# Feed-forward stage: both roundings of the product on ScalarE, output matmuls one step later, row quantisation spread, one copy on VectorE, bias rows padded

## The chip, the cores and the metric

The program runs on one core of a Trainium2 chip. The metric is device time in microseconds of one execution, and the figure that is compared is the median of several. The core has five engines that matter here: TensorE (PE in the profile; its weight loads are PEld), VectorE (DVE), ScalarE (ACT), GpSimd (POOL) and SyncE (SP), which only starts transfers. Each engine works through its own list of instructions in order, and semaphores hold an instruction until another engine has done its part.

## The reference

The model has a state-space layer, a feed-forward layer with quantised weights and activations, an attention layer and a routed layer. 16 sequences of 384 tokens pass through, 6144 rows of 512. Only the feed-forward layer is touched; its part of the reference is:

```python
def bit_linear(x, w, b):
    gamma_x = jnp.clip(jnp.max(jnp.abs(x), axis=-1, keepdims=True), 1e-05, None)
    scale_x = 127.0 / gamma_x
    x_dq = jnp.clip(jnp.round(x * scale_x), -128.0, 127.0) / scale_x
    gamma_w = jnp.clip(jnp.mean(jnp.abs(w)), 1e-05, None)
    w_dq = jnp.clip(jnp.round(w / gamma_w), -1.0, 1.0) * gamma_w
    return jnp.einsum('bsd,hd->bsh', x_dq, w_dq) + b
gate = jax.nn.silu(bit_linear(x, gate_w, gate_b))
val = bit_linear(x, val_w, val_b)
return bit_linear(gate * val, out_w, out_b)
...
h = h + _L0_ffn_ref(_layernorm(h, axis=-1), ...)
```

The inner width is 2048. So each row is normalised, rounded to whole numbers by its own maximum, multiplied with two matrices of 512 x 2048, and the product of the two results is again rounded by its own maximum and multiplied with a matrix of 2048 x 512.

## The kernel before

`ffn_phase` does the whole layer between two barriers. It first turns the three weight matrices into whole numbers (`quantise_weights`) and then takes the 6144 rows in 48 tiles of 128 rows (`TILES`). The inner width is cut into four quarters of 512 columns (`NQ`).

The order is written out by hand. Each engine has a function `step(s)`, and `run_tiles` runs it for step 0, 1, 2 and so on, unrolled four times in a hardware loop. `s.t(d)` is the tile number of the step plus d, `s.live(d)` says whether that tile exists, and `s.slot(d)` is its buffer. So in one step an engine works on several tiles: on the step's own tile t, on later ones (t+2, t+3) whose input is prepared, and on the one before, t-1, whose output is finished.

For tile t and each quarter q, TensorE multiplies the transposed row block `xT` with the gate weights (L1245, four matmuls of 512 columns), adds the gate bias with one more matmul (L1246) and multiplies with the value weights (L1251, four matmuls). The bias matmul has only 9 rows: the bias is held in three bf16 parts, and the inverse of the row's scale in three parts too (`gate_bias_parts`, `inv_scale_T`). The results stand in PSUM banks of 512 columns, two for gates and two for values, taken in turn.

ScalarE turns the gate quarter into silu (L1121). VectorE drains the value quarter with its scale and bias (L1205). GpSimd multiplies both (L1085) into `val`, and VectorE takes the maximum of each quarter (L1180). When all four are there, VectorE makes the row's scale `hidden_scale` (L1191 to L1196).

In the next step the product is rounded. ScalarE scales it and adds a large constant that makes the f32 number whole (L1125), and VectorE takes the constant off, clips and writes bf16 (L1200). TensorE transposes the result in 16 blocks of 128 (L1262, into two PSUM banks `psH`), ScalarE copies each bank to `hidden_int_T` (L1111, 1024 columns each), and TensorE runs the 16 output matmuls (L1272). VectorE adds scale, bias and input (L1221) and SyncE stores the tile.

VectorE also prepares tile t+3: statistics (L1147 to L1151), normalisation with a square root that GpSimd takes (L1071, L1153), the maximum (L1155), scales (L1158 to L1163), rounding (L1165, L1172) and the three parts of the inverse scale (L1169 to L1176). TensorE transposes this (L1234, L1235) and ScalarE copies it out (L1104, L1105). TensorE's step before is, in order: four quarters of gate and value for tile t, the first half of the hidden transposes of tile t-1, the x transposes of tile t+2, the second half of the hidden transposes, and all 16 output matmuls of tile t-1.

## Time and profile before

| | us |
|---|---|
| three runs, median (lowest to highest) | 4011.55 (4003.42 to 4030.64) |
| the profiled execution | 4019.53 |
| its span, first to last instruction | 4017.8 |
| feed-forward stage, first load to last store | about 1474 to 2254 |

Busy shares over the whole span: TensorE 77%, VectorE 61%, ScalarE 32%, GpSimd 40%. Times in the rows below are microseconds from the start of the span unless they are marked ns. A row of a timeline gives the start, the length, the engine, the line in the kernel, the operation, output and inputs, and a count where several instructions of one kind are merged (the start is then the first one's, the length covers all). A bracket at its end gives the idle time ahead of it and what ended that. Matmuls are pipelined, so the length of a merged row is a little longer than the time to the next row's start. Some matmul records can be missing, and a count may be one short.

### The profile page before, as it was taken

How to read it: one execution, taken by the hardware profiler on the slowest of the kernel's cores; microseconds unless marked ns; L12 is line 12 of the kernel's file. 1: busy time of each engine (PE TensorE's matmuls, PEld its weight loads, DVE VectorE, ACT ScalarE, POOL GpSimd, SP SyncE). 2: the span in 40 equal slices, each digit the busy share in tenths (PEclk: the TensorE clock that was granted, in tenths of full speed). 3: DMA queues.
4: the chain of work that ended last, by engine and by line, in shares of the span. 5: the costliest groups of instructions: out<-in, count | busy, mean ns of one | idle time of the engine just before them, and what ended most of it. 6: DMA issues, size and time to landing. Idle time of an engine off the chain costs nothing. (4 is left out here: it accounts for less than half of the span.)

```text
span 4017.8 us, 67863 instructions
## 1 busy us (share of the span) xinstructions
PE 3108.9 (77%) x22737; PEld 1850.9 (46%) x22856; DVE 2469.1 (61%) x4896; ACT 1296.2 (32%) x2380; POOL 1601.3 (40%) x1526
## 2 busy tenths in 40 slices
PE   0445998899999818888888399999997594799950
PEld 0444555555555403333333156666665494444420
DVE  9554665656555488888888556666654767511135
ACT  0102444444434334545445333333331620011100
POOL 5896544445444314444444111111111025422247
PEclk6555999999989959999999799999998555899975
DMA  1001000000000130001010211111111363244469
GB/s 59 0 0 32 23 23 20 23 24 22 22 23 20 35 135 32 31 31 37 31 37 29 84 51 49 49 48 51 48 35 43 124 197 111 92 136 136 136 206 361
DMA packets 139083, 265.95 MB, mean 66 GB/s; under 512 B 23134, under 2 KB 43246, under 8 KB 135727
## 3 DMA queue, kind: packets, MB, share of 16 engines
q1 hardware_dynamic: 121848, 210.30, 15.0%
q0 software_dynamic: 17024, 52.57, 4.2%
q8 instruction: 165, 2.70, 0.3%
q14 instruction: 46, 0.38, 0.0%
HBM read 155.20 MB, written 98.70 MB: 63 GB/s over the span
## 5 line engine op out<-in xcount | busy, mean ns | idle before, releaser
L1085 POOL TENSOR_TENSOR ffn_val<-ffn_val,ffn_gate 128x512 f32<-128x512 f32 x192 | 252.6, 1325 | 402.1 <-DVE ffn_val L1205 401.8
L2507 PE MATMUL exp_ps<-expert_weights,exp_xT 128*128 x832 | 375.1, 594 | 0.0
L481 POOL TENSOR_TENSOR ssd_dA_steps<-ssd_dA,ssd_causal 128x2048 f32<-128x2048 f32 x48 | 187.7, 3911 | 259.1 <-DVE ssd_dA L619 259.1
L262 PE MATMUL tok_ps<-tok_Wa,tok_V 128*128 128x64 f32 x512 | 117.0, 423 | 213.8 <-POOL tok_Wa L243 206.6
L808 PEld LDWEIGHTS ssd_ps<-ssd_x_dt,ssd_mixing_matrix 64*64 64x64 f32 x6144 | 205.2, 137 | 164.7 <-issue 164.5
L2481 DVE COPY exp_y<-exp_ps 128x512 f32<-128x512 f32 x104 | 71.9, 691 | 332.2 <-PE exp_ps L2507 332.2
L1740 PE MATMUL att_ps<-att_x_parts,att_qkv_ternary 128*128 128x384 bf16 x1536 | 271.9, 328 | 2.8 <-DVE att_x_parts L1602 2.5
L1251 PE MATMUL ffn_ps<-ffn_val_ternary,ffn_x_int_T 128*128 128x512 bf16 x756 | 199.9, 384 | 48.6 <-DVE ffn_val L1205 41.8
L808 PE MATMUL ssd_ps<-ssd_x_dt,ssd_mixing_matrix 64*64 64x16 f32 x6144 | 233.0, 210 | 0.0
L799 PE MATMUL ssd_ps<-ssd_out_wT,ssd_YT 128*128 128x512 f32 x384 | 215.3, 644 | 10.0 <-DVE ssd_mixing_matrix L647 9.3
L647 DVE TENSOR_TENSOR ssd_mixing_matrix<-ssd_decay_matrix,ssd_CB_masked 128x512 f32<-128x512 f32 x192 | 206.2, 1112 | 24.4 <-ACT ssd_decay_matrix L561 21.7
L2507 PEld LDWEIGHTS exp_ps<-expert_weights,exp_xT 128*128 128x128 f32 x832 | 150.6, 191 | 150.2 <-issue 150.2
L262 PEld LDWEIGHTS tok_ps<-tok_Wa,tok_V 128*128 128x128 f32 x512 | 111.6, 331 | 220.0 <-issue 220.0
L1125 ACT ACTIVATE ffn_val<-ffn_val,ffn_magic,ffn_hidden_scale 128x512 f32<-128x512 f32 x192 | 154.7, 807 | 176.3 <-DVE ffn_hidden_scale L1196 176.3
L2464 ACT ACTIVATE exp_xT<-exp_ps 128x512 f32<-128x512 f32 x104 | 62.1, 597 | 445.4 <-PE exp_ps L2496 445.4
L1245 PE MATMUL ffn_ps<-ffn_gate_ternary,ffn_x_int_T 128*128 128x512 bf16 x745 | 197.7, 382 | 1.5 <-issue 0.3
L772 PE MATMUL ssd_ps<-ssd_dA_steps,ssd_strictly_later 128*128 128x512 f32 x384 | 194.3, 652 | 0.0
L1740 PEld LDWEIGHTS att_ps<-att_x_parts,att_qkv_ternary 128*128 128x128 bf16 x1536 | 149.5, 99 | 91.7 <-DVE att_x_parts L1602 2.9
L1610 DVE TENSOR_TENSOR att_masked_scores<-att_ps,att_decay_mask 128x512 f32<-128x512 f32 x192 | 119.2, 683 | 97.1 <-PE att_ps L1766 97.1
L1121 ACT ACTIVATE ffn_gate<-ffn_ps,ffn_gate_val_scale 128x512 f32<-128x512 f32 x192 | 129.7, 675 | 149.3 <-PE ffn_ps L1246 149.3
L1200 DVE TENSOR_SCALAR ffn_hidden_int<-ffn_val 128x512 bf16<-128x512 f32 x192 | 167.0, 870 | 12.6 <-ACT ffn_val L1125 12.6
L1272 PE MATMUL ffn_ps<-ffn_out_ternary,ffn_hidden_int_T 128*128 128x512 bf16 x733 | 170.5, 381 | 2.2 <-issue 0.3
(389 smaller groups left out, 6964.7 us busy)
## 6 DMA issues: line engine op xcount, KB each, us to landing
y_rows<-exp_y SPq DMA_DIRECT2D x104, 256.0 KB, 2.0
h<-ssd_result SPq DMA_DIRECT2D x48, 256.0 KB, 2.1
ffn_h<-h SPq DMA_DIRECT2D x48, 256.0 KB, 2.7
h<-ffn_result SPq DMA_DIRECT2D x48, 256.0 KB, 2.0
att_h<-h SPq DMA_DIRECT2D x16, 768.0 KB, 6.3
att_h_again<-h SPq DMA_DIRECT2D x16, 768.0 KB, 5.1
h<-att_result SPq DMA_DIRECT2D x48, 256.0 KB, 2.1
rt_h<-h SPq DMA_DIRECT2D x48, 256.0 KB, 2.7
```

What stands on the lines that cost most here:

```text
L262: last = pe.matmul(o, v1[:, u, h, :], r, start=True, stop=True)
L481: pool.tensor_tensor(R[:, :, :], dA[:, p, :].unsqueeze(2).broadcast_to([P, HEADS, CH]), spread(u01[:, :], 1, HEADS), ALU.mult).then_inc(R_ ...
L647: tt(M[:, hh, :], E[:, hh, :], spread(CBm[:, :], 1, 8), ALU.mult).then_inc(M_ready, 1)
L772: pe.matmul(SG[i % 2][:, :], lst[:, :], R[:, 8 * i:8 * i + 8, :].rearrange("p h l -> p (h l)"), start=True, stop=True).then_inc(seg_in_psu ...
L799: last = pe.matmul(PO[:, :], YT[:, k, :], wo[:, k, :], start=(k == 0), stop=(k == KB - 1))
L808: last = pe.matmul(PY[r, HD * hh:HD * hh + HD], M[r, hh, :], xdt[r, p, HD * hh:HD * hh + HD], start=True, stop=True)
L1085: pool.tensor_tensor(vp[:, p, c], vp[:, p, c], gp[:, c], ALU.mult).then_inc(product_ready, 1)
L1245: pe.matmul(psG[q % 2][:, :], x[:, k, :], gq[:, k, quarter(q)], start=(k == 0), stop=False)
L1251: last = pe.matmul(psV[q % 2][:, :], x[:, k, :], vq[:, k, quarter(q)], start=(k == 0), stop=(k == KB - 1))
L1272: last = pe.matmul(psO[:, :], hT[:, k, :], oq[:, k, :], start=(k == 0), stop=(k == HB - 1))
L1740: last = pe.matmul(bank[:, 0:SEQ], wqkv[:, k, col + P * b:col + P * b + P], xs[:, p, part, k, :], start=(part == 0 and k == 0), stop=(part ...
L2507: last = pe.matmul(Y[s.slot()][:, :], xT[:, s.slot(0, 2), k, :], wall[:, k, bass.ds(e, 1), :].rearrange("p a n -> p (a n)"), start=(k == 0 ...
```

## The change

For the hidden row, ScalarE does both roundings: after the addition of the constant (now L1143) a second instruction adds its negative and writes bf16 (L1149), without clipping. VectorE's rounding is gone. The second rounding of quarter q-1 stands behind the first rounding of quarter q.

TensorE's transposes and output matmuls are cut into halves and put between the quarters. The second halves belong to tile t-2, so the whole lasts one step longer (TILES + 2). ScalarE still copies the first half of the transposed row, now as the last thing in its step (L1168); VectorE copies the second half (L1247).

The preparation of tile t+3 on VectorE is cut into three pieces that stand between the drains, with fewer small instructions, since scales and inverses are made three at a time. The three parts of the inverse scale are made by GpSimd (L1091 to L1097). `gate_bias_parts` and `inv_scale_T` get 128 rows, of which all but 9 are zero, so that the bias matmul has the shape of the others. Loads run four tiles ahead instead of three, and the addition of the output bias moves to a later step.

```diff
-        gbp = sb("gate_bias_parts", [NPP, HID], BF16)
+        gbp = sb("gate_bias_parts", [P, HID], BF16)
...
+                dve.memset(gbp[:, :], 0.0)
```

ScalarE:

```diff
-            def hT_copy(s, j):
-                act.wait_ge(hT_in_psum, 2 * s.t(-1) + j + 1)
-                if j == 0 and s.live(-2):
-                    act.wait_ge(out_in_psum, s.t(-1))
-                act.activation(hT[:, 8 * j:8 * j + 8, :].rearrange("p k n -> p (k n)"), psH[j][:, :], ACT.Copy)\
-                   .then_inc(hT_copied, 1)
...
+            def integer(s, q):
+                act.wait_ge(hscaled, NQ * s.t(-1) + q + 1)
+                if s.live(-2):
+                    act.wait_ge(hT_in_psum, 2 * s.t(-2) + q // 2 + 1)
+                act.activation(hq[:, quarter(q)], vp[:, s.slot(-1, 2), quarter(q)], ACT.Identity, bias=magic[:, 1:2])\
+                    .then_inc(hint_ready, 1)
 
             def step(s):
                 for q in range(NQ):
...
+                        silu(s, q)
                     if s.live(-1):
...
+                        rounded(s, q)
+                        if q:
+                            integer(s, q - 1)
                 if s.live(-1):
-                    hT_copy(s, 0)
-                    hT_copy(s, 1)
+                    integer(s, NQ - 1)
                 if s.live(2):
                     xT_copy(s, 2)
+                if s.live(-1):
+                    act.wait_ge(hT_in_psum, 2 * s.t(-1) + 1)
+                    if s.live(-2):
+                        act.wait_ge(out0_done, s.t(-1))
+                    act.activation(hT[:, 0:8, :].rearrange("p k n -> p (k n)"), psH[0][:, :], ACT.Copy).then_inc(h0_copied, 1)
```

VectorE:

```diff
+            def step(s):
+                if s.live(-1):
+                    hidden_scale(s, -1)
+                if s.live(0):
+                    drained(s, 0)
+                if s.live(3):
+                    x_stats(s, 3)
+                if s.live(0):
+                    drained(s, 1)
+                    max_of(s, 0, 0)
+                if s.live(-2):
+                    dve.wait_ge(hT_in_psum, 2 * s.t(-1))
...
+                    dve.tensor_copy(hT[:, 8:16, :].rearrange("p k n -> p (k n)"), psH[1][:, :]).then_inc(h1_copied, 1)
```

TensorE:

```diff
             def step(s):
-                for q in range(NQ):
-                    gate_and_val(s, q)
-                hidden_transpose(s, 0)
+                gate_and_val(s, 0)
+                hidden_transpose(s, -2, 1)
+                gate_and_val(s, 1)
+                out_half(s, -2, 1)
+                gate_and_val(s, 2)
+                hidden_transpose(s, -1, 0)
+                gate_and_val(s, 3)
                 if s.live(2):
                     x_transpose(s, 2)
-                hidden_transpose(s, 1)
-                out_half(s, 0)
-                out_half(s, 1)
+                out_half(s, -1, 0)
```

How the lists stand now is seen best in the order of instructions. In such a row the line number comes first, then the operation, output and inputs, the size, and a count.

TensorE, before, from the last quarter of one step into the next one:

```order
L1245 MATMUL ffn_ps<-ffn_gate_ternary,ffn_x_int_T 128x512 x4
L1246 MATMUL ffn_ps<-ffn_gate_bias_parts,ffn_inv_scale_T 128x512
L1251 MATMUL ffn_ps<-ffn_val_ternary,ffn_x_int_T 128x512 x4
L1262 MATMUL ffn_psH<-ffn_identity,ffn_hidden_int 128x128 x8
L1234 MATMUL ffn_ps<-ffn_identity,ffn_x_int 128x128 x4
L1235 MATMUL ffn_ps<-ffn_identity,ffn_x_int 9x128
L1262 MATMUL ffn_psH<-ffn_identity,ffn_hidden_int 128x128 x8
L1272 MATMUL ffn_ps<-ffn_out_ternary,ffn_hidden_int_T 128x512 x16
```

All transposes of the hidden row and all 16 output matmuls stood together behind the four quarters. TensorE now, from the value matmuls of quarter 0 of a step to the gate of quarter 3:

```order
L1298 MATMUL ffn_ps<-ffn_val_ternary,ffn_x_int_T 128x512 x4
L1309 MATMUL ffn_psH<-ffn_identity,ffn_hidden_int 128x128 x8
L1292 MATMUL ffn_ps<-ffn_gate_ternary,ffn_x_int_T 128x512 x4
L1293 MATMUL ffn_ps<-ffn_gate_bias_parts,ffn_inv_scale_T 128x512
L1298 MATMUL ffn_ps<-ffn_val_ternary,ffn_x_int_T 128x512 x4
L1319 MATMUL ffn_ps<-ffn_out_ternary,ffn_hidden_int_T 128x512 x8
L1292 MATMUL ffn_ps<-ffn_gate_ternary,ffn_x_int_T 128x512 x4
L1293 MATMUL ffn_ps<-ffn_gate_bias_parts,ffn_inv_scale_T 128x512
L1298 MATMUL ffn_ps<-ffn_val_ternary,ffn_x_int_T 128x512 x4
L1309 MATMUL ffn_psH<-ffn_identity,ffn_hidden_int 128x128 x8
L1292 MATMUL ffn_ps<-ffn_gate_ternary,ffn_x_int_T 128x512 x4
```

The hidden transposes and output matmuls now stand in halves between them; the first output half stands at the end of the step, behind quarter 3 and the x transposes.

ScalarE, before, the end of a step inside the loop (ISA and REGISTER_ALU rows are waits and their counts):

```order
L1121 ACTIVATE ffn_gate<-ffn_ps,ffn_gate_val_scale 128x512
L1125 ACTIVATE ffn_val<-ffn_val,ffn_magic,ffn_hidden_scale 128x512
L1108 ISA
L1111 ACTIVATE ffn_hidden_int_T<-ffn_psH 128x1024
L1108 REGISTER_ALU
L1111 ACTIVATE ffn_hidden_int_T<-ffn_psH 128x1024
L1101 REGISTER_ALU
L1103 ISA
L1104 ACTIVATE ffn_x_int_T<-ffn_ps 128x512
L1105 ACTIVATE ffn_inv_scale_T<-ffn_ps 9x128
```

ScalarE now, the same place:

```order
L1137 ACTIVATE ffn_gate<-ffn_ps,ffn_scales 128x512
L1143 ACTIVATE ffn_val<-ffn_val,ffn_magic,ffn_hidden_scale 128x512
L1148 REGISTER_ALU
L1149 ACTIVATE ffn_hidden_int<-ffn_val,ffn_magic 128x512 x2
L1127 REGISTER_ALU
L1129 ISA
L1130 ACTIVATE ffn_x_int_T<-ffn_ps 128x512
L1131 ACTIVATE ffn_inv_scale_T<-ffn_ps 9x128
L1165 ISA
L1168 ACTIVATE ffn_hidden_int_T<-ffn_psH 128x1024
```

Two second roundings have come in behind the last silu, and the copy of the hidden row has moved from ahead of the x copy to behind it.

VectorE now, around its new copy (before, the transposed hidden row was no work of VectorE's):

```order
L1215 SCALAR_TENSOR_TENSOR ffn_val<-ffn_ps,ffn_scales,ffn_val_bias 128x512
L1220 TENSOR_REDUCE ffn_hidden_max<-ffn_val 128x1
L1244 REGISTER_ALU
L1247 COPY ffn_hidden_int_T<-ffn_psH 128x1024
L1212 REGISTER_ALU
L1215 SCALAR_TENSOR_TENSOR ffn_val<-ffn_ps,ffn_scales,ffn_val_bias 128x512
```

The copy has come in between. The drain ahead of it is that of quarter 1, the one behind it that of quarter 2.

## Rows read from the trace of the kernel before

**Rows 1.** Even stretch: us; busy us of PE, PEld, DVE, ACT, POOL; PEclk, DMA, GB/s.

```profile
1560.00:2200.00 640.00, 556.90 (x2921) 241.88 (x2980) 566.12 (x1347) 324.38 (x489) 293.29 (x245) 1.00 0.10 33
```

**Rows 2.** Waits in the same stretch: total us, times, longest.

```profile
PE ffn_psH L1262 <- DVE ffn_hidden_int L1200: 39.7, 41, 1.0
PE ffn_ps L1251 <- DVE ffn_val L1205: 34.5, 40, 1.1
```

**Rows 3.** Timeline of TensorE over one tile: start, length, what.

```profile
1815.71 3.62 PE L1272 MATMUL ffn_ps<-ffn_out_ternary,ffn_hidden_int_T 128*128 128x512 bf16 x15
1819.16 1.03 PE L1245 MATMUL ffn_ps<-ffn_gate_ternary,ffn_x_int_T 128*128 128x512 bf16 x4
1820.12 0.39 PE L1246 MATMUL ffn_ps<-ffn_gate_bias_parts,ffn_inv_scale_T 9*128 9x512 bf16 x1
...
1821.31 1.03 PE L1245 MATMUL ffn_ps<-ffn_gate_ternary,ffn_x_int_T 128*128 128x512 bf16 x4
...
1828.94 0.61 PE L1262 MATMUL ffn_psH<-ffn_identity,ffn_hidden_int 128*128 128x128 bf16 x8
...
1829.85 0.40 PE L1262 MATMUL ffn_psH<-ffn_identity,ffn_hidden_int 128*128 128x128 bf16 x4
```

**Rows 4.** Timeline of TensorE at the ends: first gate matmuls, last output matmuls.

```profile
1500.16 1.03 PE L1245 MATMUL ffn_ps<-ffn_gate_ternary,ffn_x_int_T 128*128 128x512 bf16 x4
...
1520.73 1.02 PE L1245 MATMUL ffn_ps<-ffn_gate_ternary,ffn_x_int_T 128*128 128x512 bf16 x4
...
2225.68 0.81 PE L1245 MATMUL ffn_ps<-ffn_gate_ternary,ffn_x_int_T 128*128 128x512 bf16 x3
...
2246.30 4.51 PE L1272 MATMUL ffn_ps<-ffn_out_ternary,ffn_hidden_int_T 128*128 128x512 bf16 x16
```

**Rows 5.** Timeline of all engines: a drain that waited for its value matmuls.

```profile
1494.52 1.04 PE L1251 MATMUL ffn_ps<-ffn_val_ternary,ffn_x_int_T 128*128 128x512 bf16 x4
...
1495.60 0.75 DVE L1205 SCALAR_TENSOR_TENSOR ffn_val<-ffn_ps,ffn_gate_val_scale,ffn_val_bias 128x512 f32<-128x512 f32 x1 [0.62 <-PE ffn_ps L1251]
```

**Rows 6.** Timeline of ScalarE in the same tile.

```profile
1820.54 0.69 ACT L1121 ACTIVATE ffn_gate<-ffn_ps,ffn_gate_val_scale 128x512 f32<-128x512 f32 x1 [2.99 <-PE ffn_ps L1246]
...
1825.68 0.67 ACT L1121 ACTIVATE ffn_gate<-ffn_ps,ffn_gate_val_scale 128x512 f32<-128x512 f32 x1
1826.25 0.80 ACT L1125 ACTIVATE ffn_val<-ffn_val,ffn_magic,ffn_hidden_scale 128x512 f32<-128x512 f32 x1
...
1831.65 1.02 ACT L1111 ACTIVATE ffn_hidden_int_T<-ffn_psH 128x1024 bf16<-128x1024 bf16 x1 [1.04 <-PE ffn_psH L1262]
...
1833.05 0.25 ACT L1105 ACTIVATE ffn_inv_scale_T<-ffn_ps 9x128 bf16<-9x128 bf16 x1
```

**Rows 7.** Timeline of VectorE in the same tile.

```profile
1827.27 0.74 DVE L1205 SCALAR_TENSOR_TENSOR ffn_val<-ffn_ps,ffn_gate_val_scale,ffn_val_bias 128x512 f32<-128x512 f32 x1
1827.93 0.41 DVE L1200 TENSOR_SCALAR ffn_hidden_int<-ffn_val 128x512 bf16<-128x512 f32 x1
...
1831.08 1.27 DVE L1180 TENSOR_REDUCE ffn_hidden_max<-ffn_val 128x1 f32<-128x512 f32 x2
```

**Rows 8.** Groups by line and shape, whole program: count, busy us, mean ns, idle before.

```profile
L1085 POOL TENSOR_TENSOR ffn_val<-ffn_val,ffn_gate 128x512 f32<-128x512 f32 x192 | 252.6, 1325 | 402.1 <-DVE ffn_val L1205 401.8
L2481 DVE COPY exp_y<-exp_ps 128x512 f32<-128x512 f32 x104 | 71.9, 691 | 332.2 <-PE exp_ps L2507 332.2
L1509 ACT ACTIVATE att_o_parts<-att_o_proj_w 128x512 bf16<-128x512 f32 x48 | 30.2, 630 | 54.2 <-DVE att_o_proj_w L1628 54.2
L934 DVE TENSOR_TENSOR ffn_out_ternary<-ffn_q_above,ffn_q_below 128x1024 bf16<-128x1024 bf16 x8 | 5.5, 692 | 0.6
```

**Rows 9.** TensorE behind its longest pause in the stage; the stretch is as in rows 1.

```profile
1510.06 1.14 PE L1251 MATMUL ffn_ps<-ffn_val_ternary,ffn_x_int_T 128*128 128x512 bf16 x4 [4.25 <-DVE ffn_val L1205]
1511.00 1.91 PE L1245 MATMUL ffn_ps<-ffn_gate_ternary,ffn_x_int_T 128*128 128x512 bf16 x4
...
1510.00:1513.00 3.00, 2.94 (x9) 0.97 (x9) 2.77 (x5) 2.76 (x5) 1.47 (x2) 0.64 0.00 0
```

More of the change, by code:

```diff
@@ L1048, in step @@
             def step(s):
-                if s.live(3):
-                    if s.live(-1):
-                        sp.wait_ge(hob_ready, s.t())
-                        sp.wait_ge(x_int_ready, s.t())
-                    load(s, 3)
-                if s.live(-1):
-                    sp.wait_ge(result_ready, s.t())
-                    sp.dma_start(tile(hout_v, s.t(-1)), res[:, s.slot(-1), :]).then_inc(stored[s.slot(-1)], 16)
-            for t in range(3):
+                if s.live(4):
+                    sp.wait_ge(hob_ready, s.t(1))
+                    sp.wait_ge(x_int_ready, s.t(1))
+                    load(s, 4)
+                if s.live(-2):
+                    sp.wait_ge(result_ready, s.t(-1))
+                    sp.dma_start(tile(hout_v, s.t(-2)), res[:, s.slot(-2), :]).then_inc(stored[s.slot(-2)], 16)
+            for t in range(4):
                 load(s0, t)
-            run_tiles(sp, 0, TILES + 1, U, step, peel=4, drop=3)
+            run_tiles(sp, 0, TILES + 2, U, step, peel=4, drop=4)
             for i in range(4):
@@ new lines, in inverse_parts @@
+            def inverse_parts(s, d):
+                three = lambda ap: ap.broadcast_to([P, 3])
+                part = lambda i: xq[:, D + 3 * i:D + 3 * i + 3]
+                i = inv[:, s.slot(d, 2), 1:2]
+                pool.wait_ge(scales_ready, s.t(d + 1))
+                if s.live(d - 1):
+                    pool.wait_ge(xT_in_psum, s.t(d))
+                tt(part(0), three(i), one3[:, :], ALU.mult).then_inc(part_made, 1)
+                pool.wait_ge(part_made, 3 * s.t(d) + 1)
+                tt(left[:, :], i, part(0)[:, 0:1], ALU.subtract).then_inc(part_made, 1)
+                pool.wait_ge(part_made, 3 * s.t(d) + 2)
+                tt(part(1), three(left[:, :]), one3[:, :], ALU.mult).then_inc(part_made, 1)
+                pool.wait_ge(part_made, 3 * s.t(d) + 3)
+                tt(part(2), three(left[:, :]), part(1), ALU.subtract).then_inc(parts_ready, 1)
@@ L1088, in step, with product @@
+            def product(s, q):
+                c = quarter(q)
+                pool.wait_ge(silu_done, NQ * s.t() + q + 1)
+                pool.wait_ge(val_drained, NQ * s.t() + q + 1)
+                tt(vp[:, s.slot(0, 2), c], vp[:, s.slot(0, 2), c], gp[:, c], ALU.mult).then_inc(product_ready, 1)
+            def step(s):
+                product(s, 0)
                 if s.live(3):
                     inverse_root(s, 3)
+                product(s, 1)
+                if s.live(1):
+                    add_bias(s, 1)
+                product(s, 2)
+                product(s, 3)
+                if s.live(3):
+                    inverse_parts(s, 3)
@@ new lines, in silu, with rounded @@
+            def silu(s, q):
+                act.wait_ge(gate_in_psum, NQ * s.t() + q + 1)
+                if s.live(-1):
+                    act.wait_ge(product_ready, NQ * s.t(-1) + q + 1)
+                act.activation(gp[:, quarter(q)], psG[q % 2][:, :], ACT.Silu, scale=sc[:, s.slot(), 1:2]).then_inc(silu_done, 1)
+            def rounded(s, q):
+                v = vp[:, s.slot(-1, 2), quarter(q)]
+                if q == 0:
+                    act.wait_ge(max_ready, s.t())
+                act.activation(v, v, ACT.Identity, bias=magic[:, 0:1], scale=so[:, s.slot(-1), 1:2]).then_inc(hscaled, 1)
@@ new lines, in hidden_scale @@
+            def hidden_scale(s, d):
+                sl = s.slot(d)
+                max_of(s, d, NQ - 1)
+                dve.drain()
+                dve.tensor_reduce(ah[:, 4:5], ah[:, 0:NQ], AX.X, ALU.max)
+                dve.drain()
+                ts(ah[:, 5:6], ah[:, 4:5], 1e-5, 1.0 / 127.0, ALU.max, ALU.mult)
+                ts(so[:, sl, 0:1], ah[:, 4:5], 1e-5, gam_w[:, 2:3], ALU.max, ALU.mult)
+                dve.drain()
+                dve.reciprocal(so[:, sl, 1:2], ah[:, 5:6]).then_inc(max_ready, 1)
@@ L1223, in _ @@
             for d in range(3):
+                x_stats(s0, d)
+                normalise(s0, d)
                 quantise_x(s0, d)
[L1225 removed]
+            run_tiles(dve, 0, TILES + 2, U, step, peel=4, drop=4)
         @block.tensor
```

203 lines of the change are left out of this document (90 added, 113 removed).

## The prediction

> **What bounds the kernel now.** The change touches one stage, the feed-forward, which is the middle fifth of the program. Three views were read in this order: the table of stretches, to see how busy each engine is once that stage runs evenly; the waits of the same stretch, to see who stands still for whom; and the timeline of one tile, engine by engine, to see in which order these waits fall. The stretch [rows 1] has VectorE busy for 566 of 640 us, TensorE for 557, ScalarE for 324 and GpSimd for 293, with TensorE's granted clock at 1.00, that is 2.4 GHz, throughout. From the start of tile 2's first gate matmul to that of tile 47's [rows 4] are 704.95 us for 45 tiles: **15.67 us a tile**.
>
> What TensorE itself has to do for a tile comes from its timeline [rows 3]. Sixteen output matmuls take 1815.71 to 1819.16, 3.45 us, 0.216 each. A quarter (four gate matmuls, the bias matmul, four value matmuls) takes 1819.16 to 1821.31, 2.15 us, where nine matmuls at 0.216 would be 1.94: 0.21 is lost around the bias matmul, which has only 9 rows. Thirteen transposes (8 of the hidden row, then 5 of x) take 1828.94 to 1829.85, 0.07 each. So the pure work is 36 x 0.216 + 3.45 + 21 x 0.07 = 7.78 + 3.45 + 1.47 = 12.70 us. Of the 15.67, 0.84 go to the bias matmuls and 1.8 to two waits for VectorE (39.7 + 34.5 us over 41 tiles [rows 2]); the rest is small. VectorE is the pace and TensorE follows it closely.
>
> **What the change takes off VectorE** is real. Per tile the four roundings to bf16 go (L1200, 0.41 us where nothing is in the way [rows 7]), and so do nine tiny instructions; one copy of 128x1024 comes. ScalarE gets four more instructions and loses one copy: four times (silu 0.57 + first rounding 0.70 + second rounding 0.62) and 1.7 us of copies make 9.3 us a tile. GpSimd gets four instructions on three columns; even at the price of a whole product each, 1.33 us [rows 8], it would be busy for 7.2 + 5.3 = 12.5 us. Padding the bias rows gives TensorE 0.21 x 4 = 0.84 us. If busy time decided, the tile would fall to 12.7 us. It doesn't decide: every engine runs its list in order, so I followed the new lists.
>
> **The three places where TensorE must wait.** In the new list each transpose or output half stands directly behind a quarter of gate and value, and what it waits for stands, on the other engine, behind the evacuation of that same quarter. The wait is then the length of that chain less what TensorE has of its own meanwhile, and nothing that is done earlier can shorten it. Latencies: the bias matmul's start to silu's start is 0.42 (1820.12, 1820.54), so silu starts 4 x 0.216 + 0.42 = 1.28 after a quarter's start [rows 3, 6]; the value matmuls' start to the drain's start is 1.08, and an end reaches a waiter in 0.04 [rows 5]. ScalarE: silu to the next 0.57, first rounding 0.80 long and 0.70 to the next [rows 6]. The second rounding (SBUF, f32 to bf16, a bias from a column, no scale from one) isn't in the trace. Bounds: 0.63, the plain f32 to bf16 copy of 512 [rows 8], and 0.80, the first rounding; I take the middle, 0.72 long and 0.62 to the next.
>
> A, the transposes of the first half, behind quarter 2. They need the second rounding of quarter 1, which ScalarE does behind silu 2 and first rounding 2: 1.28 + 0.57 + 0.70 + 0.72 + 0.04 = 3.31 after quarter 2's start, then four transposes, 0.28: 3.59. Without waiting it is 1.94 + 0.56 = 2.50. **A = 1.09.**
>
> B, the second output half, behind quarter 1. It needs VectorE's new copy, which stands behind the drain of quarter 1 and a maximum: from the start of the value matmuls 1.08, drain 0.66 to the next (1827.27 to 1827.93), maximum 0.60 (two take 1.27, each 0.67 long) [rows 5, 7], the copy, 0.04. The copy reads 1024 bf16 from PSUM, and no row has that. Below: 0.69, VectorE's 1024-column instruction with all operands bf16; above: twice the 0.69 of 512 f32 columns from PSUM, 1.38 [rows 8]. Its operands are all 16 bits wide, as in the first, so I take 0.69. In all 3.07, less the value matmuls' own 0.86. **B = 2.21.**
> The Trainium skill ("PSUM — Partial Sum Buffer", Specifications (TRN2)) has VectorE move neighbouring 2-byte elements at 0.52 ns each and others at 1.04. By it the copy would be 0.53 us or 1.06 us plus a fixed part, and the first agrees with the 0.69 taken.
>
> C, the first output half, the last thing in the step, behind quarter 3 and the x transposes. It needs ScalarE's copy of the first half, which now stands last in ScalarE's list: silu 3, first rounding 3, second roundings 2 and 3, the x copy, the copy of the nine rows, the copy itself: 1.28 + 0.57 + 0.70 + 0.62 + 0.62 + 0.48 (1831.65 to 1833.05 is 1.40 for a hidden copy and the x copy behind it, and the hidden copy, 1.02 long, takes 0.92 of it) + 0.20 (its row has 0.25, less an overlap like the others') + 1.02 + 0.04 = 5.53 after quarter 3's start [rows 6]. TensorE's own work meanwhile is 1.94 + 0.35 = 2.29. **C = 3.24.** Before, this copy stood ahead of the x copy and the output matmuls followed at once.
>
> I looked for something longer in the ring. The row's maximum must reach ScalarE before the first rounding of the next step, which is asked for 5.53 + 1.73 + 1.28 + 0.57 = 9.1 us after quarter 3's start. The last drain ends at 1.08 + 1.08 + 0.74 = 2.9, the product at about 4.3, and 4.8 us are left for two maxima, the rounding of x and four small instructions. The four small GpSimd instructions lie in the same gap. If that cover were gone they would cost up to 5.3 us a tile.
>
> **The sum.** A tile becomes 12.70 + 1.09 + 2.21 + 3.24 = **19.24 us**, 3.57 more than 15.67; 45 of them make +160.7. Ends: the step of tile 1 took 20.57 (1500.16 to 1520.73) [rows 4] and becomes 12.70 - 2.29 + 1.09 + 3.24 = 14.74, -5.8. From tile 47's start to the end of its last output matmul it was 25.1 (2225.68 to 2246.30 + 4.51); now a step of 19.24, then ScalarE's roundings 5.4, copy 1.0, eight matmuls 1.7, transposes 0.6, copy 0.9, eight matmuls 1.7: 30.5, +5.4. Step 0 gives the bias's 0.8 back. In all +160. The bias rows' memset runs on VectorE ahead of its wait for the constants; uncovered it would be 1.4 us, by twice the 512-column row. The profiled execution took 4019.5 us and would take 4180; it lies 8 us above the median of the three runs, 4011.55, so the forecast is **4172 us**. Its own range: second rounding at 0.63 gives 18.97 and 4160, copy at 1.38 with rounding at 0.80 gives about 20.2 and 4213.
>
> **Rivals.** (1) TensorE keeps its own pace: the three copies and roundings are there in time, VectorE's relief counts in full, and the tile is 12.70: 45 x -2.97 = -134, 3878 us. For it: all engines have room by busy time. Against: it needs chain C to be 2.29 instead of 5.53, with silu alone at 1.28. It decides when A, B and C together are under 2.97. Chance 0.04. (2) The clock falls. C is a pause of 3.24 in every step. Pauses of 1.1 passed at full clock for 640 us, while behind one of 4.25 four gate matmuls took 1.91 instead of 1.03 and the granted clock of the stretch was 0.64, so 1.2 GHz for most of it [rows 1 to 3, 9]. Behind C stand 3.7 us of matmuls; if about 1.5 us are lost on them in each step, 45 x 1.5 = 68 more, 4240. Chance 0.13.
> The Trainium skill ("TensorE: Matmul & The Clock Gate", Why this matters for your kernels) warns of idle gaps between bursts of matmuls, behind which the engine is back at its lower level; the trace agrees for 4.25 us and is silent on 3.24.
> (3) The chains overlap more than back-to-back rows show, worth one wait such as B: 17.03 a tile, +61, 4073. Chance 0.13. (4) VectorE still sets the pace and nothing changes: 4012. VectorE's 13.9 us a tile [rows 1] only shrink, so 0.02. The forecast itself: 0.68.
>
> **How the numbers follow.** Cases (1) and (4), and the lower part of (3), are left out: 4130 to 4250. A measurement of this kernel can tell about 1% from no change. Faster by over 1% is case (1), 0.04; within 1% is (4) and a tail of (3), 0.03; slower is the rest, 0.93.
>
> **What would show it.** In the after trace's table of stretches TensorE busy near two thirds in an even stretch; in its waits three rows of TensorE, some 50 us for A (transposes for ScalarE's second rounding), 100 for B (output matmuls for VectorE's copy), 145 for C (output matmuls for ScalarE's copy); quarters of 1.94; a step near 19.2. Wrong would be: steps below 16, one of these rows missing, GpSimd or the row maximum as a releaser, or a granted clock under 1.

## The result, and the profile after

The changed kernel takes **4287.23 us** (median of 4 runs, 4274.79 to 4292.02) against 4010.38 us for the kernel before (4003.42 to 4030.64). The ratio is 1.066, with a 95% interval of 1.064 to 1.069: slower, by 277 us in the medians. The forecast was 4172, with a range up to 4250.

| | before | after |
|---|---|---|
| profiled execution, us | 4019.53 | 4292.02 |
| its span, us | 4017.8 | 4290.1 |
| first gate matmul of the stage | 1489.06 | 1498.62 |
| last output matmul's end | 2250.8 | 2526.5 |
| one tile, tiles 2 to 46, us | 15.67 | 21.47 |

The stage grew by 1027.9 - 761.8 = 266 us of the 272 by which the spans differ. It began 9.6 us later, and what lies behind it was 3.4 us shorter. In the runs further down, whose code ahead of the stage is the same, its first gate matmul comes anywhere from 1472 to 1502 us, so those two figures are scatter.

First the table of stretches of the changed kernel, in the columns of [rows 1]: the even stretch, then 3 us inside one of the long pauses, then 4 us right behind it.

```profile
1562.00:2484.00 922.00, 652.52 (x3063) 291.34 (x3125) 489.18 (x977) 409.41 (x645) 343.62 (x424) 0.88 0.07 24
2015.00:2018.00 3.00, 0.19 (x2) 0.06 (x1) 2.59 (x5) 3.00 (x6) 2.04 (x4) 0.92 0.48 174
2018.00:2022.00 4.00, 3.64 (x9) 1.35 (x10) 1.68 (x6) 0.21 (x1) 0.20 (x1) 0.50 0.00 1
```

VectorE, busy 566 of 640 us in [rows 1], is now busy 489 of 922: VectorE at 53% is the next busiest behind TensorE, which is at 71%. The granted clock, 1.00 all through [rows 1], is 0.88 on average, and 0.50 (1.2 GHz) in the 4 us behind the pause.

The waits of TensorE in the same stretch, as in [rows 2]:

```profile
PE ffn_ps L1319 <- ACT ffn_hidden_int_T L1168: 133.6, 43, 3.2
PE ffn_ps L1319 <- DVE ffn_hidden_int_T L1247: 87.6, 43, 2.0
PE ffn_psH L1309 <- ACT ffn_hidden_int L1149: 43.1, 43, 1.1
```

These are C (3.11 us each), B (2.04) and A (1.00). They stand where the prediction put them, with the releasers it named. Together the profile gives them 6.15 us a tile, against 6.54 forecast, but the two don't count alike: the profile's idle time begins at the end of the last matmul, which it models, and the forecast counted from start to start. The rows below allow the forecast's way of counting.

TensorE over a step and into the next, as in [rows 3]. L1292 is gate, L1293 the padded bias, L1298 value, L1309 the hidden transposes, L1319 output:

```profile
2000.80 1.03 PE L1292 MATMUL ffn_ps<-ffn_gate_ternary,ffn_x_int_T 128*128 128x512 bf16 x4
...
2002.74 0.61 PE L1309 MATMUL ffn_psH<-ffn_identity,ffn_hidden_int 128*128 128x128 bf16 x8
...
2004.26 1.03 PE L1298 MATMUL ffn_ps<-ffn_val_ternary,ffn_x_int_T 128*128 128x512 bf16 x4
2007.33 1.90 PE L1319 MATMUL ffn_ps<-ffn_out_ternary,ffn_hidden_int_T 128*128 128x512 bf16 x8 [2.04 <-DVE ffn_hidden_int_T L1247]
2009.07 1.03 PE L1292 MATMUL ffn_ps<-ffn_gate_ternary,ffn_x_int_T 128*128 128x512 bf16 x4
...
2011.01 0.39 PE L1309 MATMUL ffn_psH<-ffn_identity,ffn_hidden_int 128*128 128x128 bf16 x4
2012.48 0.40 PE L1309 MATMUL ffn_psH<-ffn_identity,ffn_hidden_int 128*128 128x128 bf16 x4 [1.08 <-ACT ffn_hidden_int L1149]
2012.71 1.03 PE L1292 MATMUL ffn_ps<-ffn_gate_ternary,ffn_x_int_T 128*128 128x512 bf16 x4
...
2014.65 0.39 PE L1281 MATMUL ffn_ps<-ffn_identity,ffn_x_int 128*128 128x128 bf16 x4
...
2018.36 3.57 PE L1319 MATMUL ffn_ps<-ffn_out_ternary,ffn_hidden_int_T 128*128 128x512 bf16 x8 [3.17 <-ACT ffn_hidden_int_T L1168]
2021.72 1.91 PE L1292 MATMUL ffn_ps<-ffn_gate_ternary,ffn_x_int_T 128*128 128x512 bf16 x4
2023.43 0.63 PE L1293 MATMUL ffn_ps<-ffn_gate_bias_parts,ffn_inv_scale_T 128*128 128x512 bf16 x1
2023.86 1.28 PE L1298 MATMUL ffn_ps<-ffn_val_ternary,ffn_x_int_T 128*128 128x512 bf16 x4
2024.98 0.61 PE L1309 MATMUL ffn_psH<-ffn_identity,ffn_hidden_int 128*128 128x128 bf16 x8
```

Up to the pause C the start-to-start distances of quarters and output halves are the forecast's: the quarter from 2000.80 to 2002.74 is 1.94, the output half from 2007.33 to 2009.07 is 1.74. Counted in the same way, B is 2007.33 - 2004.26 less the value matmuls' 0.86, 2.21. A is 2012.48 - 2011.01 less 0.28 of transposes, 1.19, and C is 2018.36 - 2014.65 less 0.35 of transposes, 3.36. Over the 43 steps of the even stretch the medians are A 1.11, B 2.20 and C 3.28, where 1.09, 2.21 and 3.24 were forecast. Behind the pause C the output half takes 3.36 and the quarter 3.26 (2021.72 to 2024.98): 1.6 + 1.3 = 2.9 us lost in this step, in a stretch for which the sum had nothing.

The ends, as in [rows 4]: tile 2, tile 47 and the last output half.

```profile
1529.49 1.03 PE L1292 MATMUL ffn_ps<-ffn_gate_ternary,ffn_x_int_T 128*128 128x512 bf16 x3
...
2495.63 1.03 PE L1292 MATMUL ffn_ps<-ffn_gate_ternary,ffn_x_int_T 128*128 128x512 bf16 x4
...
2524.59 1.90 PE L1319 MATMUL ffn_ps<-ffn_out_ternary,ffn_hidden_int_T 128*128 128x512 bf16 x8 [0.79 <-DVE ffn_hidden_int_T L1247]
```

966.14 us for 45 tiles are **21.47 us a tile**. TensorE's pure work (12.70, forecast) and the three waits as the profile counts them (6.15) make 18.85; 2.6 us a tile are left, 118 us in all. The prediction had named a granted clock under 1 as a sign that it is wrong, and that sign is there.

Last, ScalarE's list behind silu 3, which makes C, as in [rows 6]:

```profile
2014.07 0.69 ACT L1137 ACTIVATE ffn_gate<-ffn_ps,ffn_scales 128x512 f32<-128x512 f32 x1 [1.65 <-PE ffn_ps L1293]
2014.65 0.80 ACT L1143 ACTIVATE ffn_val<-ffn_val,ffn_magic,ffn_hidden_scale 128x512 f32<-128x512 f32 x1
2015.36 1.32 ACT L1149 ACTIVATE ffn_hidden_int<-ffn_val,ffn_magic 128x512 bf16<-128x512 f32 x2
2016.59 0.58 ACT L1130 ACTIVATE ffn_x_int_T<-ffn_ps 128x512 bf16<-128x512 bf16 x1
2017.06 0.25 ACT L1131 ACTIVATE ffn_inv_scale_T<-ffn_ps 9x128 bf16<-9x128 bf16 x1
2017.22 1.00 ACT L1168 ACTIVATE ffn_hidden_int_T<-ffn_psH 128x1024 bf16<-128x1024 bf16 x1
```

And the groups of the even stretch whose cost the prediction had bounded (columns as in [rows 8]): the second rounding, the copy on VectorE, and the first of GpSimd's four small instructions.

```profile
L1149 ACT ACTIVATE ffn_hidden_int<-ffn_val,ffn_magic 128x512 bf16<-128x512 f32 x172 | 117.8, 709 | 0.0
...
L1247 DVE COPY ffn_hidden_int_T<-ffn_psH 128x1024 bf16<-128x1024 bf16 x43 | 29.3, 681 | 0.0
...
L1091 POOL TENSOR_TENSOR ffn_x_int<-ffn_inv_scales,ffn_ones 128x3 bf16<-128x3 f32 x42 | 15.9, 378 | 0.0
```

The second rounding took 0.71 (0.72 forecast, 0.62 to the next in the row of two), the copy 0.68 (0.69 forecast).

### The profile page after: what moved, and what is told of

The parts are those of the page before. It is cut to its first block and busy times, and to the rows that moved or that the text cites. A ratio compares the mean times of both kernels' runs of the same rounds, so it can differ in the third digit from the quotient of the medians.

```text
span 4290.1 us, 67970 instructions
## 1 busy us (share of the span) xinstructions
PE 3188.5 (74%) x22736; PEld 1894.4 (44%) x22856; DVE 2352.3 (55%) x4419; ACT 1370.5 (32%) x2524; POOL 1641.9 (38%) x1721
## 5 line engine op out<-in xcount | busy, mean ns | idle before, releaser
L1319 PE MATMUL ffn_ps<-ffn_out_ternary,ffn_hidden_int_T 128*128 128x512 bf16 x744 | 239.7, 476 | 243.9 <-ACT ffn_hidden_int_T L1168 146.9
L1215 DVE SCALAR_TENSOR_TENSOR ffn_val<-ffn_ps,ffn_scales,ffn_val_bias 128x512 f32<-128x512 f32 x192 | 144.0, 750 | 434.0 <-PE ffn_ps L1298 433.6
L1137 ACT ACTIVATE ffn_gate<-ffn_ps,ffn_scales 128x512 f32<-128x512 f32 x192 | 131.9, 687 | 558.7 <-PE ffn_ps L1293 557.2
L1319 PEld LDWEIGHTS ffn_ps<-ffn_out_ternary,ffn_hidden_int_T 128*128 128x128 bf16 x768 | 78.9, 112 | 368.5 <-issue 202.0
L1292 PE MATMUL ffn_ps<-ffn_gate_ternary,ffn_x_int_T 128*128 128x512 bf16 x743 | 233.1, 442 | 3.0 <-issue 1.4
L1298 PE MATMUL ffn_ps<-ffn_val_ternary,ffn_x_int_T 128*128 128x512 bf16 x747 | 199.2, 386 | 2.8 <-DVE ffn_val L1215 1.7
```

The source lines that it names most:

```text
L1292: pe.matmul(psG[q % 2][:, :], x[:, k, :], gq[:, k, quarter(q)], start=(k == 0), stop=False)
L1298: last = pe.matmul(psV[q % 2][:, :], x[:, k, :], vq[:, k, quarter(q)], start=(k == 0), stop=(k == KB - 1))
L1319: last = pe.matmul(psO[:, :], hT[:, k, :], oq[:, k, :], start=(k == 0), stop=(k == HB - 1))
```

## The experiments

What had to be told apart: do the 2.6 us a tile beyond the waits come from the clock that falls behind a pause (theory 1), or from something in the matmuls themselves, such as buffers shared with the copies or the padded bias rows (theory 2)? And do the three orders named as A, B and C cost what the sum says? "A tile" is read as above, from tile 2's first gate matmul to tile 47's. The last two columns count, over the 45 steps from tile 2 to tile 47, the output halves behind B and behind C that were slow: over 1.95 us from their first matmul to the next gate matmul, where the full clock gives 1.74. They are counts of one profiled execution of each kernel. (The expectations below use a narrower count, of unbroken rows of over 0.3 us a matmul: 22 of 46 behind B and 23 of 41 behind C in the changed kernel, 32 of 46 behind B in filler12. It leaves out halves in which only the first matmuls were slow, and five behind C whose row is broken by a missing record, all five slow.)

| kernel | median us | ratio to before, 95% | tile us | slow behind B, of 45 | slow behind C, of 45 |
|---|---|---|---|---|---|
| changed | 4287 | 1.064 to 1.069 | 21.47 | 27 | 30 |
| filler12 (C filled) | 4230 | 1.048 to 1.063 | 20.40 | 36 | none |
| filler_b (B filled) | 4264 | 1.059 to 1.066 | 20.70 | none | 45 |
| filler_bc (both) | 4191 | 1.043 to 1.048 | 19.08 | none | none |
| unpadded | 4327 | 1.072 to 1.084 | 22.65 | 43 | 28 |
| c_early (no C) | 4083 | 1.011 to 1.021 | 17.06 | 22 | no pause |
| ab_early (C alone) | 4075 | 1.013 to 1.018 | 17.12 | no pause | 45 |
| abc_early | 3930 | 0.970 to 0.982 | 13.78 | none | none |
| best | 3894 | 0.967 to 0.973 | 13.15 | none | none |
| best_unpadded | 3903 | 0.970 to 0.977 | 13.43 | none | none |
| before_padded | 4016 | 0.999 to 1.004 | 15.66 | | |

### Is it the clock? Filling the pauses

**filler12** puts idle matmuls into pause C, behind the wait that was there anyway:

```diff
                     if j == 0 and s.live(d - 1):
                         pe.wait_ge(result_ready, s.t(d))
+                    if j == 0:
+                        for _ in range(12):
+                            pe.matmul(psO[:, :], idb[:, :], gbp[:, 0:512], start=True, stop=True)
                     pe.wait_ge((h0_copied, h1_copied)[j], s.t(d + 1))
```

> The changed kernel with 12 extra 128x512 matmuls of TensorE (the identity by a row of bias parts, into the output accumulator that the next matmul starts afresh) in the pause ahead of the first output half, 12 x 0.216 = 2.6 us. They fill most of pause C (3.1 us) and delay nothing. In the changed kernel a tile takes 21.47 us: 12.70 of TensorE's pure work at 2.4 GHz, 6.06 of waits (A 1.0, B 2.0, C 3.1), and 2.7 that are left. Theory 1, the clock: the 2.7 are matmuls at 1.2 GHz behind pause C. Then the granted clock goes back to about 1.00, output halves take about 1.9 us each, a tile 18.8, and the time is 4287 - 45 x 2.7 = about 4166 us. Theory 2, the output and gate matmuls are slow for a reason of their own (buffers shared with the copies, or all 128 rows of the bias matmul at work): the time stays at about 4287 us, with the clock at 0.88 in the stage.

Measured: 4230 us, 57 less, where 121 less was expected. (Three of its four runs took 4229 to 4231 us; the fourth took 4274, with a granted clock of 0.844 over the whole span instead of 0.856, so the number of slow halves may well differ between runs of one kernel.) The timeline of TensorE shows both what worked and what didn't:

```profile
1702.85 3.05 PE L1322 MATMUL ffn_ps<-ffn_out_ternary,ffn_hidden_int_T 128*128 128x512 bf16 x8 [2.04 <-DVE ffn_hidden_int_T L1247]
...
1712.25 2.76 PE L1319 MATMUL ffn_ps<-ffn_gate_bias_parts,ffn_identity 128*128 128x512 bf16 x11
1715.32 1.90 PE L1322 MATMUL ffn_ps<-ffn_out_ternary,ffn_hidden_int_T 128*128 128x512 bf16 x8 [0.30 <-ACT ffn_hidden_int_T L1168]
...
1723.59 3.31 PE L1322 MATMUL ffn_ps<-ffn_out_ternary,ffn_hidden_int_T 128*128 128x512 bf16 x8 [2.04 <-DVE ffn_hidden_int_T L1247]
```

Behind the filled pause the half takes 1.90, in every step. But the same eight matmuls behind B, with a pause of 2.04, take 3.05 and 3.31: 36 of 45 are slow there now, against 27 in the changed kernel. So my expectation was wrong in thinking that C alone brings the fall; 2.04 us is a pause that can bring it too. Two runs followed, with B filled as well (8 matmuls into the buffer of the transposed x row, free at that time) and with B alone filled:

```diff
+                    if j == 1:
+                        for _ in range(8):
+                            pe.matmul(psX[:, :], idb[:, :], gbp[:, 0:512], start=True, stop=True)
                     pe.wait_ge((h0_copied, h1_copied)[j], s.t(d + 1))
```

> The changed kernel with both long pauses filled: 12 extra 128x512 matmuls ahead of the first output half (pause C, as in filler12) and 8 more ahead of the second (pause B, 2.04 us, 8 x 0.216 = 1.73), these into the buffer of the transposed x row, which is free then. With C alone filled, 32 of 46 output halves behind B still ran at half clock. Theory 1 (any pause of 2 us can bring the fall, and the missing 2.7 us a tile are all clock): nothing falls any more, granted clock 1.00, a tile 18.8 us, 4287 - 121 = about 4166 us. Theory 2 (the remaining slow halves have another cause than idleness): 4230 us as with C filled.

> The changed kernel with pause B alone filled by 8 extra 128x512 matmuls; pause C (3.1 us) stays silent. In the changed kernel 22 output halves behind B and 23 behind C ran at half clock, about one in each step. Theory 1a (there is about one fall a step, behind whichever long pause is left): nearly all of the 46 halves behind C are slow, and the time is about 4240 to 4287 us. Theory 1b (the falls behind B and C are independent of each other): the 22 behind B go, those behind C stay 23, about 4287 - 60 = 4227 us, with half of the C halves fast.

Measured with both filled: 4191 us. The stretch and TensorE's first gate matmuls of tiles 2 and 47:

```profile
1560.00:2360.00 800.00, 730.25 (x3892) 338.47 (x3891) 477.80 (x955) 399.55 (x629) 336.77 (x415) 1.00 0.08 27
```

```profile
1518.19 1.03 PE L1292 MATMUL ffn_ps<-ffn_gate_ternary,ffn_x_int_T 128*128 128x512 bf16 x4
...
2376.76 1.03 PE L1292 MATMUL ffn_ps<-ffn_gate_ternary,ffn_x_int_T 128*128 128x512 bf16 x4
```

The granted clock is 1.00 through the stage, no half is slow, and a tile takes 19.08 us. The matmuls of the layer, the padding, the copies and who releases whom are as they were; only that TensorE was busy in the pauses is new. This settles theory 1: the clock costs 21.47 - 19.08 = 2.39 us a tile, 45 x 2.39 = 108 us in the profiles, 96 in the medians (4287 - 4191). Of the 2.6 us a tile that were left above, 0.2 are not the clock: 19.08 against the 18.85 of pure work and waits. That comes mostly from the two ways of counting a wait. Against theory 2, the same output matmuls run beside the same copies, with the same padded bias rows. 4191 is 25 us above the 4166 expected. The stage took 920 us (1488.5 to 2408.5), 158 more than before and 108 less than in the changed kernel, where 121 less was expected; the other 12 us are not in the stage and within the scatter between runs.

The same sum can be had without a control, half by half. In the changed kernel a slow half and the quarter behind it lost 1.68 us on average behind B and 1.98 behind C (1.26 to 2.94), against 1.74 and 1.94 at full clock: 27 x 1.68 + 30 x 1.98 = 45 + 59, about 105 us, beside the 108 of the control.

With B alone filled: 4264 us, inside what theory 1a expected (4240 to 4287) and above theory 1b's 4227. All 45 halves behind C are slow now, where 30 were:

```profile
1707.44 2.96 PE L1322 MATMUL ffn_ps<-ffn_out_ternary,ffn_hidden_int_T 128*128 128x512 bf16 x8 [3.09 <-ACT ffn_hidden_int_T L1168]
```

The two pauses are not independent: with one filled, the other brings the clock down more often. Of the 96 us that both fillers gave, C filled gave 57 and B filled only 23. Why 3.1 us, where it is the only long pause, brings the fall each time while the same pause beside B brings it in 30 of 45 steps, and 2.04 us in 27 to 43 of 45, is left open.

### Is it the padding? The bias rows back to 9

```diff
-  pe.matmul(psG[q % 2][:, :], sT[:, s.slot(0, 2), :], gbp[:, quarter(q)], start=False, stop=True)
+  pe.matmul(psG[q % 2][:, :], sT[0:NPP, s.slot(0, 2), :], gbp[0:NPP, quarter(q)], start=False, stop=True)
```

> The changed kernel with the bias matmul on 9 rows again, as before the change; all else stays. Theory 1 (clock falls behind pause C): each quarter loses about 0.2 us around the bias matmul again, at most 0.84 a tile, part of it hidden in waits whose chains start later too: 10 to 38 us more, 4297 to 4325 us, granted clock as it is (0.88 in the stage). Theory 2b, the padding itself (128 rows at work instead of 9) brings the clock down: the fall goes, 2.7 us a tile less 0.84, about 4200 us.

Measured: 4327 us, 40 more (about 2 us beyond the expected 4297 to 4325), with more slow halves (71 in all against 57), not fewer. Theory 2b, that 128 working rows bring the clock down, is refuted. The tile grew by 1.18 us: the bias matmuls give 0.84, the waits are 0.2 shorter (A 0.92, B 2.04, C 3.00), and the slow halves with their quarters lost 128 us instead of 105, 0.5 a tile. So the waits hide only a quarter of the 0.84 here, and the clock adds to it. To price the padding where TensorE sets the pace, and where it doesn't, the same edit was made in the fast kernel below, and the padding alone was put into the kernel before:

> The reordered kernel 'best' (3894 us, 13.15 us a tile, TensorE waiting for almost nothing) with the bias matmul on 9 rows again. The prediction gave padding 0.21 us a quarter, 0.84 us a tile. Where TensorE sets the pace that must show in full: 13.15 + 0.84 = 14.0 us a tile, 3894 + 38 = 3932 us. In the changed kernel taking the padding out cost 1.2 us a tile, 40 us, with pauses and falls of the clock mixed in. If the loss around a 9-row matmul is hidden even here, 3894 us.

> The kernel before with the bias rows padded to 128 and nothing else changed. By the prediction's reading VectorE sets the pace there and TensorE follows: the 0.84 us that TensorE saves in a tile turn into waits for VectorE, the tile stays at 15.67 us, and the time at about 4011 us (within 10). If TensorE's own work is on the path, 45 x 0.84 = 38 us less, 3973 us.

Without padding the fast kernel's tile goes from 13.15 to 13.43, not to 14.0; 3903 against 3894 us, which the intervals don't tell apart. The quarters do get longer, 2.15 again (1700.93 to 1703.08) for 1.94:

```profile
1700.93 1.03 PE L1297 MATMUL ffn_ps<-ffn_gate_ternary,ffn_x_int_T 128*128 128x512 bf16 x4
1701.89 0.38 PE L1298 MATMUL ffn_ps<-ffn_gate_bias_parts,ffn_inv_scale_T 9*128 9x512 bf16 x1
1702.20 1.04 PE L1303 MATMUL ffn_ps<-ffn_val_ternary,ffn_x_int_T 128*128 128x512 bf16 x4
1703.08 0.61 PE L1314 MATMUL ffn_psH<-ffn_identity,ffn_hidden_int 128*128 128x128 bf16 x8
```

But a wait of 0.4 us a tile that the padded kernel had (17.0 us over 41 tiles, for VectorE's copy) is gone here: TensorE used to stand in it and now works in it. From start to start that wait was 0.56 (0.55 in the median), and 0.84 - 0.56 is the 0.28 by which the tile grew. In the kernel before, padding changes nothing (4016 us, ratio 0.999 to 1.004, tile 15.66), as the reading "VectorE is the pace" said. TensorE's busy time in the stretch of [rows 1] falls from 556.90 to 533.30 us, and its wait for the drains grows from the 34.5 of [rows 2] to 67.0, in the waits of TensorE:

```profile
PE ffn_ps L1253 <- DVE ffn_val L1207: 67.0, 82, 1.7
PE ffn_psH L1264 <- DVE ffn_hidden_int L1202: 39.7, 41, 1.0
```

### Are A, B and C the cause? Moving the three operations

**c_early** moves ScalarE's copy of the first half from the end of its step to just ahead of silu 3. The transposes that it copies are done by then, and ScalarE would wait for quarter 3's gate anyway. h0_copy(s) stands for the four lines taken out at the end.

```diff
                 for q in range(NQ):
+                    if q == NQ - 1 and s.live(-1):
+                        h0_copy(s)
                     if s.live(0):
                         silu(s, q)
...
                 if s.live(2):
                     xT_copy(s, 2)
-                if s.live(-1):
-                    act.wait_ge(hT_in_psum, 2 * s.t(-1) + 1)
-                    if s.live(-2):
-                        act.wait_ge(out0_done, s.t(-1))
-                    act.activation(hT[:, 0:8, :].rearrange("p k n -> p (k n)"), psH[0][:, :], ACT.Copy).then_inc(h0_copied, 1)
```

> The changed kernel with ScalarE's copy of the first hidden half moved from the end of its step to just ahead of silu 3. The copy then runs while TensorE does quarter 3, and wait C (3.1 us) goes; A and B stay. Theory 1 (clock falls because of C): C and the 2.7 us of slow matmuls both go, a tile takes 12.70 + 1.0 + 2.0 = 15.7 us, 4287 - 45 x 5.8 = about 4026 us, granted clock 1.00. A variant, where pause B (2.0 us) is enough for a fall too: 1 to 1.5 us a tile more, 4070 to 4095 us. Theory 2 (slow matmuls have another cause): only C goes, 4287 - 45 x 3.1 = about 4147 us.

Measured: 4083 us, as the variant of theory 1 had it (4070 to 4095). C is gone and the half at its place follows the x transposes directly, while B, 2.3 us here, still brings the clock down in 22 of 45 steps, at 1.60 us each:

```profile
2003.30 1.90 PE L1322 MATMUL ffn_ps<-ffn_out_ternary,ffn_hidden_int_T 128*128 128x512 bf16 x7
...
2011.81 3.50 PE L1322 MATMUL ffn_ps<-ffn_out_ternary,ffn_hidden_int_T 128*128 128x512 bf16 x8 [2.27 <-DVE ffn_hidden_int_T L1250]
```

**ab_early** takes out A and B instead and leaves C: ScalarE's second rounding of quarter 1 goes ahead of silu 2, and VectorE's copy between the first drain and the x statistics (the lower part of the diff; its old place, behind the first maximum, is emptied).

```diff
                     if s.live(-1):
                         rounded(s, q)
-                        if q:
-                            integer(s, q - 1)
+                        if q == 1:
+                            integer(s, 0)
+                            integer(s, 1)
                 if s.live(-1):
-                    integer(s, NQ - 1)
+                    integer(s, 2)
+                    integer(s, 3)
...
                     drained(s, 0)
+                if s.live(-2):
+                    dve.wait_ge(hT_in_psum, 2 * s.t(-1))
...
+                    dve.tensor_copy(hT[:, 8:16, :].rearrange("p k n -> p (k n)"), psH[1][:, :]).then_inc(h1_copied, 1)
                 if s.live(3):
                     x_stats(s, 3)
```

> The changed kernel with A and B taken out (second rounding of quarter 1 ahead of silu 2, VectorE's copy ahead of the statistics), ScalarE's copy of the first half left at the end of its step, so that C (3.1 us) is the one wait. By the waits alone a tile takes 12.70 + 3.1 = 15.8 us, 4287 - 45 x 5.7 = about 4031 us. With the clock falling behind nearly every C, 1.7 to 2.0 us more in each tile, about 4110 us; with half of them, 4070 us.

Measured: 4075 us, a tile of 17.12. One wait is left, 3.1 us in each step (139.5 us, 45 times, from tile 2 to tile 47), and all 45 halves behind it are slow. 12.70 + 3.1 = 15.8, so here the clock costs 1.3 us a tile, less than the 1.7 to 2.0 expected for "nearly every C":

```profile
1702.78 3.17 PE L1324 MATMUL ffn_ps<-ffn_out_ternary,ffn_hidden_int_T 128*128 128x512 bf16 x8 [3.17 <-ACT ffn_hidden_int_T L1156]
1705.79 1.03 PE L1297 MATMUL ffn_ps<-ffn_gate_ternary,ffn_x_int_T 128*128 128x512 bf16 x4
```

The fall ends with the output half; the gate matmuls behind it run at 1.03 again, where the changed kernel had 1.91 in the step shown. What a fall behind C costs therefore differs between kernels with the same pause: 1.3 us here, 20.70 - 19.08 = 1.6 with B filled, 2.0 on average in the changed kernel and 2.9 in its step shown.

**abc_early** makes all three moves at once.

> The changed kernel with all three operations that TensorE waits for moved ahead of the evacuation of the quarter before: ScalarE's second rounding of quarter 1 ahead of silu 2 (A), VectorE's copy between the first drain and the statistics (B), ScalarE's copy ahead of silu 3 (C). Theory 1: all three waits and the fall of the clock go, TensorE's 12.70 us or VectorE's busy 11.5 us with its gaps set the tile at 13.0 to 13.5 us, which gives 4287 - 45 x 8.2 = about 3918 us (3895 to 3925). A rival: the new orders make VectorE's list the chain, with waits for GpSimd's products; 14.5 us a tile, about 3970 us. If the three orders were not what costs the time, above 4100 us.

Measured: 3930 us, a tile of 13.78, 5 us above the expected band and **2.4% faster than the kernel before** (1.8 to 3.0%). TensorE's waits in the stretch from 1560 to 2100:

```profile
PE ffn_ps L1324 <- DVE ffn_result L1264: 36.6, 39, 0.9
PE ffn_ps L1324 <- DVE ffn_hidden_int_T L1247: 0.4, 1, 0.4
```

A, B and C are gone, and one new wait of 0.94 us has come: the first output half now stands ready before VectorE has added up the previous tile's result from the same accumulator. **best** moves that addition ahead of VectorE's third drain, since its input is ready when quarter 2 begins:

```diff
+                if s.live(-2):
+                    dve.wait_ge(out_in_psum, s.t(-1))
...
+                    stt(res[:, s.slot(-2), :], psO[:, :], so[:, s.slot(-2), 0:1], hob[:, s.slot(-2), :],
+                        ALU.mult, ALU.add).then_inc(result_ready, 1)
                 if s.live(0):
                     drained(s, 2)
                 if s.live(3):
                     normalise(s, 3)
                 if s.live(0):
                     max_of(s, 0, 1)
-                if s.live(-2):
-                    dve.wait_ge(out_in_psum, s.t(-1))
...
```

> As abc_early (all three moved ahead), and VectorE's addition of the output result moved ahead of its third drain. In abc_early the one wait left in TensorE's list was 0.94 us a tile, the first output half for that result, and a tile took 13.9 us. Expected: this wait goes, a tile takes 12.9 to 13.1 us, 3930 - 42 = about 3888 us. If VectorE's list is then the chain, the 0.94 comes back as waits of TensorE for the drains, and the time stays at about 3930 us.

Measured: 3894 us, 3.0% faster than the kernel before (2.7 to 3.3%), a tile of 13.15. The stretch, and the one wait left in it:

```profile
1560.00:2100.00 540.00, 523.00 (x2992) 254.25 (x2991) 466.03 (x940) 391.91 (x616) 332.80 (x409) 1.00 0.12 39
```

```profile
PE ffn_ps L1324 <- DVE ffn_hidden_int_T L1247: 17.0, 41, 0.7
```

TensorE is busy 523 of 540 us at a clock of 1.00. Its pure work of 12.70 plus this wait of 0.4 gives 13.1. The work is that of the changed kernel, instruction for instruction; four of them stand elsewhere in their engines' lists, and 393 us went with that.

## Why the prediction was right and wrong

**Direction, bound and the places of the waits: right.** The change relieves VectorE, as forecast, and TensorE's waits decide instead. In the order of the prediction's steps:

- TensorE's pure work of 12.70: right. Quarters are 1.94, halves 1.74, and `best` runs at 13.15 with 0.4 of waiting in it.
- A 1.09, B 2.21, C 3.24: right. From start to start, as the sum counts them, they measured 1.11, 2.20 and 3.28; the profile's idle times (1.00, 2.04, 3.11) leave out the end of the last matmul. The copy on VectorE (0.69 taken from a range up to 1.38) took 0.68, and the second rounding (0.72, middle of its bounds) 0.71.
- GpSimd's four small instructions, at most 5.3 us: they take 0.38, 0.36, 0.21 and 0.20, and nobody waits for them. The row's maximum was in time too.
- The tile without a fall of the clock: 19.24 forecast, 19.08 measured in filler_bc. That kernel's stage is 158 us longer than before, where the sum had 160. The tile is 0.16 under the forecast, as the hidden transposes are cheaper than the 0.07 each that the sum took from a mixed run of thirteen: eight take 0.44 (2002.74 to the next gate at 2003.18).
- The ends: tiles 0 and 1 became 0.8 us shorter (30.87 against 31.67), where -6.6 was forecast. Tile 1's pauses brought the clock down too (an output half of 3.50 at 1526.16), and TensorE had two waits that the sum lacked: 1.69 for VectorE's drain at 1515.21 and a second one for ScalarE's rounding, 1.49, at 1519.19. From tile 47's start to the last output matmul it was 30.86. Before, it was 25.35 and not 25.1: the row at 2225.68 lacks the tile's first gate matmul, which stands at 2225.46. So that is +5.5, where +5.4 was forecast.
- Rival 1, TensorE at its own pace: it didn't come, and `best` shows what it needed. With A, B and C gone the time is 3894, where the rival gave 3878.

**What failed is the sum 12.70 + 1.09 + 2.21 + 3.24: it has no term for the clock behind the pauses.** It counted each pause at its own length and each matmul behind it at 0.216. The clock stood in rival 2 only, with a chance of 0.13 and about 1.5 us a step, 4240 us in all, and the range's upper end of 4250 hung on that price. Measured, with the fillers as the control, it costs 2.39 us a tile. 4172 + 108 = 4280, against 4287 measured. In parts:

- The chance. The profile had a pause of 1.1 at full clock and one of 4.25 with a fall [rows 2, 9], and 3.24 lies nearer to the second. I called the trace silent between them and still let the lower end decide, at 0.68 against 0.13. Between two rows the nearer one, or even odds, was to be taken.
- The places. B, a pause of 2.2 by the same sum, wasn't asked about at all; 27 of the 57 slow halves are behind it, and 45 of the 105 us.
- The price. For C alone rival 2 had 68 us, 1.5 in each step, and C's falls cost 59. That is near partly by luck, since two errors offset each other: a fall costs 2.0 on average, and it came in 30 of 45 steps, not in all. What put the time above rival 2's 4240, and above the range, is B.

The Trainium skill ("TensorE: Matmul & The Clock Gate", Why this matters for your kernels) warns of idle gaps of about 3 us and more between bursts. The runs agree for 3.1 us (45 of 45 in filler_b and in ab_early, 30 of 45 in the changed kernel). They show falls behind 2.04 us too, in 27 of 45 steps and in 36 of 45 in filler12, so here shorter pauses do it than those the page warns of, and the measurement decides. No output half behind a pause of 0.94 (abc_early) was slow, nor was there a fall behind 1.1 in [rows 1].

## What to carry to other kernels

In a pipeline with one list of work for each engine, an operation that another engine waits for belongs ahead of the evacuation of the next piece, not behind it: what stands behind it is delayed by the whole chain matmul, activation, rounding, however idle its own engine is. When a sum puts a pause of 2 us or more into each step of TensorE, price the matmuls behind it at 1.2 GHz as well, for each such pause, and test that with filler matmuls in the pause. An edit that frees the bounding engine is to be judged with the new order of all lists, as the same instructions gave 4287 us in one order and 3894 in another.
